# Both weightings of the values in one block at the start of a stage, with the projections that share its bank one step later

## What was changed

Both halves of a batch's probabilities are weighted at step 1 of the next stage, one right behind the other. The first half keeps bank 4, the second takes bank 7 (`dbank[1]`), which the key and value projection and the input projection used alone until now. The turns of the two results follow at steps 2 and 3, and DVE's division for both too; at steps 9 and 11 nothing of them is left. `pvs` and `rsum` get a second buffer. The exponential of step 0 waits for the first weighting of the batch before it. The key and value projection goes from step 4 to step 5, its copy and DVE's key steps one step later each, the input projection from step 6 to step 7.

```diff
-H_ORDER = [("pv", TAIL, 2, 1), ("heads", TAIL, 2, 1), ("pv", SCORES, 2, 0), ("heads", SCORES, 2, 0)]
+H_ORDER = [("pv", TAIL, 2, 0), ("heads", TAIL, 2, 0)]
-D1_ORDER = [("kv", QKV, 1, 0), ("inp", GATE, 1, 0)]
+D1_ORDER = [("pv", TAIL, 2, 1), ("heads", TAIL, 2, 1), ("kv", QKV, 1, 0), ("inp", GATE, 1, 0)]
...
+        head_bank = [hbank, bank[7]]
# TensorE
                     if step == 1 and s.active(TAIL):
-                        weigh(s, TAIL, 1, 0)
+                        weigh(s, 0)
+                        weigh(s, 1)
...
                     if step == 2:
+                        if s.active(TAIL):
+                            turn_heads(s, 0)
...
                     if step == 3:
                         if s.active(TAIL):
-                            turn_heads(s, TAIL, 1, 1)
+                            turn_heads(s, 1)
...
-                    if step == 4 and s.active(QKV):
+                    if step == 5 and s.active(QKV):
...
-                    if s.active(GATE) and step == (8 if nearly else 6):
+                    if s.active(GATE) and step == 7 and not nearly:
...
-                    if step == 9 and s.active(SCORES):
-                        weigh(s, SCORES, 0, 2)
...
-                    if step == 11:
-                        if s.active(SCORES):
-                            turn_heads(s, SCORES, 0, 3)
# ScalarE
+                    if step == 1:
+                        if s.active(SCORES):
+                            weights_of(s, 0)
+                        if s.active(TAIL):
+                            pv_copy(s, 0)
+                        if s.active(SCORES):
+                            weights_of(s, 1)
...
-                    if step == 9 and s.active(SCORES):
-                        pv_copy(s, SCORES, 0)
# VectorE
-                    stage, g = {3: (TAIL, 1), 11: (SCORES, 0)}.get(step, (None, None))
...
+                    heads = {2: (0,), 3: (1,)}.get(step, ()) if s.batch(TAIL) != B - 1 else {3: (0, 1)}.get(step, ())
+                    for g in heads if s.active(TAIL) else ():
+                        heads_sums(s, TAIL, g)
+                        heads_scaled(s, TAIL, g)
                     if s.active(QKV):
-                        for n in {6: (0,), 7: (1, 2), 8: (3,), 9: (4,)}.get(step, ()):
+                        for n in {7: (0,), 8: (1, 2), 9: (3,), 10: (4,)}.get(step, ()):
                             k_step(s, n)
```

More of the change, by code:

```diff
@@ L204, in bass_decoder_layer @@
         mneg = sb("mneg", [32, P], BF16)
-        pvs = early("pvs", [2 * S])
-        rsum = sb("rsum", [P, 2, KD, 4])
+        pvs = early("pvs", [2, 2 * S])
+        rsum = sb("rsum", [P, 2, 2, KD, 4])
         attn = sb("attn", [P, KD, D])
@@ L603, in dense, with weigh @@
                 ins.then_inc(signal, 1)
-            def weigh(s, stage, g, i):
-                r = s.ring(stage)
+            def weigh(s, g):
+                stage, r = TAIL, s.ring(TAIL)
                 pe.wait_ge(V("probs_ready"), s.count(stage, STEPS, 8 * g + 8))
@@ L610, in weigh @@
                     pe.wait_ge(V("v_ready"), s.count(stage, 1, 1))
-                bank_free(pe, H_ORDER, s, i)
+                bank_free(pe, (H_ORDER, D1_ORDER)[g], s, 0)
                 for e in range(2):
@@ L614, in weigh @@
                         for j in range(4):
-                            ins = pe.matmul(hbank[32 * j:32 * (j + 1), e * S:(e + 1) * S], vst[:, r, kt, :],
+                            ins = pe.matmul(head_bank[g][32 * j:32 * (j + 1), e * S:(e + 1) * S], vst[:, r, kt, :],
                                             prob[:, g, kt, 4 * e + j, :], start=(kt == 0), stop=(kt == KD - 1),
@@ L623, in turn_norm, with turn_heads @@
                 turn4(xn2, V("t_xn2"))
-            def turn_heads(s, stage, g, i):
-                pe.wait_ge(V("pv_copied"), s.count(stage, 2, g + 1))
-                bank_free(pe, H_ORDER, s, i)
+            def turn_heads(s, g):
+                pe.wait_ge(V("pv_copied"), s.count(TAIL, 2, g + 1))
+                bank_free(pe, (H_ORDER, D1_ORDER)[g], s, 1)
                 for n in range(2 * KD):
-                    ins = pe.transpose(hbank[:, n * P:(n + 1) * P], pvs[:, n * P:(n + 1) * P], ident[:, :])
+                    ins = pe.transpose(head_bank[g][:, n * P:(n + 1) * P], pvs[:, g, n * P:(n + 1) * P], ident[:, :])
                 ins.then_inc(V("t_heads"), 1)
@@ L703, in body @@
                         turn4(attn, V("t_attn"))
+                    if step == 5 and s.active(QKV):
+                        bank_free(pe, D1_ORDER, s, 2)
+                        for k in range(KD):
+                            ins = pe.matmul(dbank[1][:, 0:S], wkv_sb[:, k, :], xhatT[:, k, :], start=(k == 0),
+                                            stop=(k == KD - 1))
+                        ins.then_inc(V("d_kv"), 1)
+                    if s.active(GATE) and step == 7 and not nearly:
+                        pe.wait_ge(V("gated"), s.count(GATE, 1, 1))
+                        bank_free(pe, D1_ORDER, s, 3)
+                        dense(dbank[1], WiT, rT, V("d_inp"))
                     if step == 7 and s.active(TAIL):
@@ L717, in body @@
                         ins.then_inc(V("d_wo"), 1)
-                    if s.active(GATE) and step == (8 if nearly else 6):
+                    if s.active(GATE) and step == 8 and nearly:
                         pe.wait_ge(V("gated"), s.count(GATE, 1, 1))
-                        bank_free(pe, D1_ORDER, s, 1)
+                        bank_free(pe, D1_ORDER, s, 3)
                         dense(dbank[1], WiT, rT, V("d_inp"))
@@ L886, in turned_weight, with pv_copy, weights_of @@
                 copy(dst[:, :, :].rearrange("p k n -> p (k n)"), sbank[n % 2][:, :], "setup_e", scale=scale)
[L888 to L891, removed]
+            def pv_copy(s, g):
+                act.wait_ge(V("pv_ready"), s.count(TAIL, 2, g + 1))
+                wait(act, V("t_heads"), s.count(TAIL, 2, g - 1))
+                copy(pvs[:, g], head_bank[g][:, :], "pv_copied")
+            def weights_of(s, step):
+                g, kt, pair = step // 8, step % 8 // 4, step % 4
+                act.wait_ge(V("scores_ready"), s.count(SCORES, STEPS, step + 1))
+                if step % 8 == 0:
+                    wait(act, V("pv_ready"), s.count(SCORES, 2, g - 1))
+                copy(prob[:, g, kt, 2 * pair:2 * pair + 2, :],
+                     sbank[step % 2][:, :].rearrange("p (h q) -> p h q", h=2), "probs_ready", ACT.Exp,
+                     scale=1.0 / D ** 0.5)
             def body(s):
@@ L898, in body @@
                         turned_weight((step - 4) // 2)
[L899 to L906, removed]
+                    if step == 6 and s.active(QKV):
+                        act.wait_ge(V("d_kv"), s.count(QKV, 1, 1))
+                        wait(act, V("t_v"), s.count(QKV, 1, 0))
+                        wait(act, V("k_steps"), s.count(QKV, 5, 0))
+                        copy(kf[:, 0, :], dbank[1][:, 0:S], "kv_copied", ACT.Identity, bias=kv_bias[:, 0:1])
+                    if step > 1 and s.active(SCORES):
+                        weights_of(s, step)
                     if step == 1 and s.active(QKV):
@@ L910, in body @@
                         copy(xhatT[:, :, :].rearrange("p k q -> p (k q)"), tbank[:, :], "xhatT_ready")
+                    if step == 1:
[5 more added lines that the diff above has]
+                            weights_of(s, 1)
                     if step == 2:
                         if s.active(TAIL):
-                            pv_copy(s, TAIL, 1)
+                            pv_copy(s, 1)
                         if s.active(MAXROW):
@@ L929, in body @@
                         copy(qpart[:, 0], qf[:, :, :], "q_high")
[L930 to L934, removed]
                     if s.active(TAIL) and nearly and step == 4:
@@ L958, in body @@
                                  scale=0.5)
[L959 to L963, removed]
+                    if s.active(GATE) and step == 8:
                         act.wait_ge(V("d_inp"), s.count(GATE, 1, 1))
@@ L970, in body @@
                                  bias=bi_c[:, m:m + 1])
+                    if s.active(TAIL) and not nearly and step == 8:
+                        act.wait_ge(V("t_ctx"), s.count(TAIL, 1, 1))
+                        wait(act, V("r_ready"), s.count(TAIL, 1, 0))
+                        copy(csq[:, :, :].rearrange("p k q -> p (k q)"), tbank[:, :], "csq_ready", ACT.Square)
             slots(act, body)
@@ L1054, in heads_sums @@
                 dve.wait_ge(V("t_heads"), s.count(stage, 2, g + 1))
-                t = hbank[:, :].rearrange("p (e m j n) -> p (e m j) n", e=2, m=KD, j=4)
-                dve.reciprocal(rsum[:, :, :, :].rearrange("p e m j -> p (e m j)"), t[:, :, HD]).then_inc(V("sums_inv"), 1)
+                t = head_bank[g][:, :].rearrange("p (e m j n) -> p (e m j) n", e=2, m=KD, j=4)
```

(17 more changed lines are left out.)

## The program it belongs to

```python
x1 = layernorm(x)
q = (x1 @ wq + bq).reshape(B, S, 16, 16)
k = x1 @ wk + bk
v = x1 @ wv + bv
scores = einsum("bqhd,bkd->bhqk", q, k) / sqrt(256)
attn = softmax(scores, axis=-1)
out = einsum("bhqk,bkd->bqhd", attn, v).reshape(B, S, D)
x = x + out @ wo + bo
# then: retained = q_r * (decayed running sum of ctx*ctx), inp = retained @ Wi.T + bi,
#       gate = sigmoid(inp @ Wg.T + bg); a recurrence over the 256 times; a quantized product
```

## Where the time went without the edit

| | before |
|---|---|
| median of 3 runs | 1175.98 us (1175.41 to 1176.14) |
| the profiled execution's own time | 1174.76 us |
| its span in the trace | 1173.0 us |
| mean granted clock, as a share of full speed | 0.978 |
| PE busy | 1112.7 us, 95% |
| DVE busy | 921.3 us, 79% |
| ACT busy | 690.0 us, 59% |
| POOL busy | 357.2 us, 30% |

### One profiled run, no edit

The page is one execution under the profiler, slowest core; times in us unless marked ns, Lnnn a source line. Parts: engine busy times, 40 slices in busy tenths (PEclk is TensorE's granted clock), DMA queues, the critical chain, the costliest instruction groups (busy, mean ns, idle before and its releaser), DMA issues.

```text
span 1173.0 us, 33327 instructions
## 1 busy us (share of the span) xinstructions
PE 1112.7 (95%) x12645; PEld 878.9 (75%) x12645; DVE 921.3 (79%) x3080; ACT 690.0 (59%) x1574; POOL 357.2 (30%) x591
## 2 busy tenths in 40 slices
PE   3789999999999999999999999879999999999978
PEld 2456767667667767767776765559999999999968
DVE  3868888888888888888888887357888888888767
ACT  2256666666666666666666666635555555555556
POOL 2113334333333333333333423241222212221280
PEclk8679999999999999999999999999999999999989
DMA  7433543544443544454354342351221110100025
GB/s 154 82 95 92 124 120 91 122 118 105 118 118 105 113 120 112 109 123 114 98 122 118 98 114 73 109 153 57 75 61 30 30 29 26 30 30 26 25 84 205
DMA packets 113525, 109.31 MB, mean 93 GB/s; under 512 B 14550, under 2 KB 106198, under 8 KB 110294
## 3 DMA queue, kind: packets, MB, share of 16 engines
q1 hardware_dynamic: 111376, 107.07, 35.1%
q10 hardware_dynamic: 1990, 0.12, 0.1%
HBM read 69.13 MB, written 37.75 MB: 91 GB/s over the span
## 4 chain that ended last, share of the span: by engine, by line
PE 90%; DVE 3%; DMA 2%; issue 2%; ACT 1%; POOL 1%; SPq 0%; ACTq 0%; DVEq 0%; POOLq 0%
PE bank L601 14%; PE bank L805 11%; PE bank L615 10%; PE bank L648 10%; PE bank L660 10%; PE bank L762 7%; PE bank L770 5%; PE bank L715 5%; PE bank L749 5%; PE bank L593 5%; PE bank L629 2%; PE bank L694 2%; PE bank L834 1%; PE bank L844 1%; PE bank L856 1%
## 5 line engine op out<-in xcount | busy, mean ns | idle before, releaser
L1181 DVE TENSOR_REDUCE late<-bank 128x2 f32<-128x512 f32 x512 | 346.6, 684 | 104.4 <-PE bank L660 98.2
L865 ACT ACTIVATE pool<-bank 128x512 f32<-128x512 f32 x512 | 292.8, 600 | 171.5 <-PE bank L648 171.3
L660 PE MATMUL bank<-late,pool 96*128 96x256 bf16 x1024 | 202.2, 280 | 16.6 <-DVE late L1181 8.6
L648 PE MATMUL bank<-pool,late 97*128 97x512 bf16 x512 | 196.2, 385 | 4.7 <-ACT pool L865 1.2
L660 PEld LDWEIGHTS bank<-late,pool 96*128 96x128 bf16 x1024 | 97.1, 100 | 108.0 <-DVE late L1181 20.9
L865 ACT ACTIVATE xres<-bank 128x64 f32<-128x64 f32 x256 | 57.1, 223 | 149.1 <-PE bank L805 147.0
L865 ACT ACTIVATE late<-bank 128x512 f32<-128x512 f32 (+1 forms) x160 | 84.8, 530 | 75.5 <-PE bank L615 52.1
L615 PE MATMUL bank<-pool,late 128*32 128x256 f32 x2048 | 125.9, 387 | 0.5 <-ACT pool L865 0.5
L337 POOL TENSOR_SCALAR ln<-ln 128x2 f32<-128x2 f32 x64 | 14.6, 228 | 343.3 <-DVE ln L1079 343.3
L805 PE MATMUL bank<-uh,Apart 128*128 128x32 f16 x3060 | 116.8, 177 | 2.0 <-DVE uh L1266 1.8
L1266 DVE TENSOR_TENSOR uh<-attn,xres 128x64 f16<-128x64 f32 x255 | 59.0, 231 | 58.7 <-ACT xres L865 58.6
(11 more groups left out here) (130 smaller groups left out, 2255.7 us busy)
## 6 DMA issues: line engine op xcount, KB each, us to landing
pool<-q_parts SPq DMA_DIRECT2D x192, 128.0 KB, 4.0
q_parts<-late SPq DMA_DIRECT2D x96, 128.0 KB
xin<-in_x_dram SPq DMA_DIRECT2D x32, 256.0 KB, 3.2
xres<-in_x_dram SPq DMA_DIRECT2D x32, 256.0 KB, 2.8
cin<-in_ctx_dram SPq DMA_DIRECT2D x32, 256.0 KB, 3.1
x_rows<-xres SPq DMA_DIRECT2D x32, 256.0 KB, 2.1
inp_parts<-inp SPq DMA_DIRECT2D x32, 256.0 KB, 3.3
xin<-x_rows SPq DMA_DIRECT2D x64, 128.0 KB, 2.4
```

What stands on the lines that cost most here:

```text
L648: pe.matmul(sbank[step % 2][:, :], kb[0:MROW + 1, r, kt * P:(kt + 1) * P], qx[0:MROW + 1, r, h:h + 2, :], start=True, stop=True).then_inc( ...
L660: ins = pe.matmul(mbank[step % 2][:, e * S:(e + 1) * S], qx[0:MROW, r, h + e, m * P:(m + 1) * P], kb[0:MROW, r, :], start=True, stop=True)
L865: act.activation(dst, src, func, **kw).then_inc(V(signal), 1)
L1181: dve.tensor_reduce(mx[:, s.ring(MAXES, 2), H * m + h:H * m + h + 2], mbank[step % 2][:, :].rearrange("p (e q) -> p e q", e=2), AX_X, ALU. ...
```

## A guess before measuring

The prediction took TensorE to bound the kernel as long as VectorE, two maxima banks behind, keeps up. Terms of +2.2, -0.3 and -0.4 us gave +1.5 us a stage, over about 29 stages +43 us: 1219 us, between 1193 and 1236.

## Timing with the edit

Change in run time: +6.4%.

| | before | after |
|---|---|---|
| median (4 runs each, same chip) | 1175.7 us | 1249.37 us |
| range | 1174.11 to 1176.14 | 1248.94 to 1251.48 |
| ratio, 95% interval | | 1.0637 [1.0621, 1.0653] |
| span of the profiled execution | 1173.0 us | 1247.4 us |
| mean granted clock | 0.978 | 0.963 |

The change makes the kernel 73.7 us slower. 1219 us was forecast, with 1193 to 1236 as the range.

A forecast was written before the change was run, and what follows sets the result against it.

The forecast's parts named there:

- the block would save only its entries: Around the second weighting block: no product goes away, only the change of shape is saved, 0.2 us a stage, about 7 us.
- the freed steps would turn into a wait: Steps 9 to 13: VectorE's chain holds the gate product to 4.5 us behind the output product; the other 2.1 us become waiting.
- VectorE can't work ahead behind the block: Step 1: with two maxima banks, VectorE starves behind a weighting block of 3.5 us and can't work ahead.
- one block entry less and for the later input product: Per stage: one entry into a weighting block fewer and the input projection a step later, together -0.4 us.
- +2.2 us for the front: Step 1: the second weighting and its turn cost 2.2 us a stage in full.
- -0.3 for steps 9 to 13: From output product to gate product: the gate product can start 0.3 us earlier than before in each stage.
- +1.5 in all: Whole stage: +2.2, -0.3 and -0.4 us sum to +1.5 us, in about 29 stages where all parts run together.
- The strongest way to the other side: VectorE's slack elsewhere absorbs the shift, freed steps run at TensorE's pace, saved entries remain: about 1168 us; chance of faster 0.10.

## Looking back

### Why the direction was right and the time was not

The main cause of the 73.7 us is that TensorE now waits for VectorE. With the weighting of the first half gone from step 9, the steps 9 to 13 of a stage hold little for TensorE beyond scores and maxima, and each product of maxima has to wait until VectorE has read the one two steps earlier. VectorE also has an addition, statistics and two key steps there. With the statistics and the two key steps moved behind those maxima, in the same number and size, a stage took 23.29 instead of 24.38 us, none was longer, and the kernel took 1206.3 us instead of 1249.37 us.

**That the block would save only its entries: right.** The forecast was that the change takes no product away and saves about 0.2 us a stage (32 times that is 6.4 us, not quite the "about 7" that it gave). The block of 64 products takes 3.60 us (431.25 to 434.85 us), where two of 32 took 1.87 us each, 3.74 us; with the one entry less, about 0.1 us, some 0.2 us is saved.

**That the freed steps would turn into a wait: right.** Forecast was that the gate product can start 4.5 us after the output product, 0.3 us earlier than before, since VectorE's chain holds it. It starts 4.35 us after (422.51 to 426.86 us), 0.47 us earlier. TensorE's own work there is 2.40 us, so 1.95 us of a stage are waiting. A maximum over 512 columns takes 0.60 us from start to start, against 0.44 us for one step's scores and maxima products on TensorE, so that steps with nothing else in them go at VectorE's pace. The Trainium skill, "VectorE: DVE Perf Modes", in its section "Rules for kernel authors", calls `tensor_reduce` the slowest operation of VectorE. This trace does not bear that out: the addition over as many columns takes 0.61 us (422.71 to 423.32).

**That VectorE can't work ahead behind the block: right.** It sits idle for 2.20 us, until the first product of maxima behind the block.

**The step that failed first: the credit of 0.4 us for "one block entry less and for the later input product".** The forecast had +2.2 us for the front, -0.3 for steps 9 to 13 and this -0.4, +1.5 in all. Measured is +2.02 us. Steps 9 to 13 gave -0.47 and the front, with all that was credited to it, +2.49 us. Two rows of the kernel before show the turn of attn and where the front begins:

```profile
402.59 0.60 PE L593 MATMUL bank<-ident,attn 128*128 128x128 f32 x4
...
416.23 0.38 PE L648 MATMUL bank<-pool,late 97*128 97x512 bf16 x1
```

The front is the stretch from the scores of step 0 to those of step 9. It was 408.52 + 22.36 - 416.23 = 14.65 us before; after the change it is 422.51 + 24.38 - 429.75 = 17.14 us. The second weighting is 1.73 of that (scores of step 0 to those of step 2: 3.37 us before, 5.10 after) and its turn 0.44, 2.17 us together. The same work was put at 2.4 us where it left steps 9 to 13, so the forecast's +2.2 us for the front held the saving of the block already, and the credit took the entry off a second time. The rest of the 2.49 us, 0.32 us, is a wait that the forecast did not look for. Before, the key and value projection stood between the turn of the normed rows and that of attn, and covered VectorE's gating, which reads the bank that attn's turn needs; the row of 402.59, the turn of attn, has no idle time. Behind attn it covers nothing: the turn starts at 440.34 us, 0.57 us after the product of maxima before it could hand over (439.77 us). That is more than the 0.20 us which the later input product gained. With the later projections alone, put into the kernel before, a stage took 23.01 instead of 22.36 us and the kernel 17.4 us more. The forecast had counted the shift as a gain. Nor would the projections' old steps have earned the credit: with the weightings in one block and the projections where they had been, the front was 2.59 us longer, since the key and value projection then waited for VectorE's division in the bank that the two share, and a plain stage took 24.27 us.

**The step that took the time out of the range: the clock, a term that the forecast did not have.** In seven of 25 stages the waits of steps 11 to 13 (TensorE busy for 0.16 and 0.50 us of two microseconds) were followed by about 3.4 us at 1.2 GHz, and the gate product took 3.23 instead of 1.89 us; those stages last 1.68 us more. With repeated products put into the waits, all 25 stages took 24.38 us and the kernel 1234.6 us, 14.8 us less. The Trainium skill, "TensorE: Matmul & The Clock Gate", in its section "A second HAM failure mode: psum-queue depth-cycling", tells of a kernel in which small idle times of TensorE between groups of products, as it cycles through PSUM banks, let the clock swing between its two levels. This trace agrees: 0.50 and 1.00, with TensorE waiting for banks.

**The sum, on the spans:** from 1173.0 to 1247.4 us, 74.4 us. 25 stages in the middle: 25 x 2.02 = 50.5 us of longer stages and 7 x 1.68 = 11.8 us of lower clock, 62.3 of the 62.5 us seen. The stages ahead of them give 7.0 us (150.1 instead of 143.1), of which the filled waits gave back 4.5 (145.6): there too the clock was lower, 0.78 between 80 and 110 us, against 0.94 before and 1.00 with filled waits. The end gives 4.9 us; how it divides was not tried. Had the sum taken 2.02 for 1.5 us over its 29 stages, it would have come to 59 us; the clock is most of the rest. 1176 + 59 = 1235 us would still have lain within the forecast's range, up to 1236 us, and so did the run with filled waits, 1234.6 us: it is the lower clock that put 1249.37 us outside.

**The strongest way to the other side**, slack of VectorE elsewhere that absorbs the shift (about 1168 us), did not come: VectorE's slack sits behind the block, where there is nothing for it to do.

What stays open: why the clock falls in every third or fourth of stages that are otherwise alike (the stage ahead of the one shown had the same waits of 0.84 and 0.52 us and kept the full clock), and why only once in 25 with the weightings in one block and the projections at their old steps, where the wait ahead of the maxima of step 12 is 1.03 us.

### What to carry to other kernels

When two engines run in lockstep over two banks, read the filler between the steps as what gives the slower one time, not as a cost of the faster: before moving work of TensorE, add up what the other engine has between the same two steps, and move that along. For each instruction that moves, ask also which wait it had covered, as the projection had covered the gating, and count each saving once. And once the limiting engine begins to wait, count its lower clock as a term of its own.

### What the runs showed of the hardware

- The clock of TensorE can fall without one long idle time: the largest single gap named in the rows ahead of the drop is 0.84 us, with 0.52 us following. It cost 1.68 us a time, and 224 useless products made the kernel 14.8 us faster.
- 64 products of 32 columns of weights in one block took 3.60 us, against 3.74 us for two blocks of 32: the split costs 0.14 us there, and about 0.1 us at the second block's entry (the second weighting of the kernel before starts 0.32 us after the product of maxima ahead of it, which is otherwise followed after 0.22 us).
